# The last tile's low parts and the residual sum of a graph layer, shared out anew

## The edit

In the last window the letters of the eight places become P D G G D P G D; before they were P G G D G P G G. And the residual is summed in another order, in every chunk: x + 0.1 h first, without waiting for the turning back, and then 0.9 times the product turned back is added.

```diff
+    LAST = len(WINDOW) - 1
...
-    KIND = [KINDS[k] for k in K_OF]
+
+    LAST_KINDS = "PDGGDPGD"
+    KIND = [KINDS[k] if v < LAST else LAST_KINDS[g] for (v, g), k in zip(ORDER, K_OF)]
...
-            def add_residual(u):
+            def sum_residual(u):
                 dve.wait_ge(res_loaded, 64 * (u + 1))
-                dve.wait_ge(turned_back, u + 1)
-                nc.vector.scalar_tensor_tensor(out=back[:, u % 2, :], in0=back[:, u % 2, :], scalar=1.0 - ALPHA,
-                                               in1=x_res[:, :], op0=ALU.mult, op1=ALU.add).then_inc(res_summed, 1)
+                nc.vector.scalar_tensor_tensor(out=x_res[:, :], in0=h_res[:, :], scalar=ALPHA, in1=x_res[:, :],
+                                               op0=ALU.mult, op1=ALU.add).then_inc(res_summed, 1)
 
             def write_out(u):
                 dve.wait_ge(res_summed, u + 1)
-                nc.vector.scalar_tensor_tensor(out=out_sb[:, :], in0=h_res[:, :], scalar=ALPHA, in1=back[:, u % 2, :],
-                                               op0=ALU.mult, op1=ALU.add).then_inc(out_ready, 1)
+                dve.wait_ge(turned_back, u + 1)
+                nc.vector.scalar_tensor_tensor(out=out_sb[:, :], in0=back[:, u % 2, :], scalar=1.0 - ALPHA,
+                                               in1=x_res[:, :], op0=ALU.mult, op1=ALU.add).then_inc(out_ready, 1)
...
-                        add_residual(u)
+                        sum_residual(u)
```

## What the kernel has to compute

```python
h = maximum(layernorm(x, axis=-1), 0)       # x: (8192, 128) float32
out = x + (1 - 0.1) * (adj @ h) + 0.1 * L0_gnn_h   # adj: (8192, 8192) float32
```

## Baseline

| what | value |
|---|---|
| median of three runs | 810.53 us |
| profiled execution: its time, its span | 809.0 us, 807.2 us |
| TensorE busy | 772.2 us (96%) |
| GpSimd busy | 729.9 us (90%) |
| VectorE busy | 721.6 us (89%) |
| ScalarE busy | 436.6 us (54%) |
| DMA, mean over the span | 354 GB/s |

### Its profile

The page is one execution under the profiler, slowest core; times in us unless marked ns, Lnnn a source line. Parts: engine busy times, 40 slices in busy tenths (PEclk is TensorE's granted clock), DMA queues, the critical chain, the costliest instruction groups (busy, mean ns, idle before and its releaser), DMA issues.

```text
span 807.2 us, 8482 instructions
## 1 busy us (share of the span) xinstructions
PE 772.2 (96%) x2880; PEld 539.3 (67%) x2880; DVE 721.6 (89%) x782; ACT 436.6 (54%) x496; POOL 729.9 (90%) x353
## 2 busy tenths in 40 slices
PE   2789999999999999999999999999999999999997
PEld 0456766676767767776776676766776767776675
DVE  4689999999899988989898999899998989899894
ACT  3447767665554554545554555555555465455553
POOL 2579899799998999989999999989989999999996
PEclk9699999999999999999999999999999999999999
DMA  9999999999999999999999999999999999999970
GB/s 270 346 362 363 351 364 364 331 363 364 368 374 375 377 376 373 374 370 373 367 372 374 375 373 373 368 370 369 368 373 371 373 368 374 364 366 374 371 266 13
DMA packets 151595, 285.77 MB, mean 354 GB/s; under 512 B 6144, under 2 KB 16384, under 8 KB 151552
## 3 DMA queue, kind: packets, MB, share of 16 engines
q1 hardware_dynamic: 75776, 142.62, 50.9%
q10 hardware_dynamic: 75776, 142.62, 50.8%
HBM read 281.02 MB, written 4.19 MB: 353 GB/s over the span
## 4 chain that ended last, share of the span: by engine, by line
DMA 39%; DVE 24%; PE 20%; issue 7%; POOL 5%; ACTq 3%; ACT 2%; DVEq 0%; POOLq 0%
DMA adj_sb<-in_adj_dram 35%; DVE raw_t L442 11%; DVE plain_t L442 5%; PE acc L508 5%; POOL a_lo L277 5%; PE acc L517 5%; PE acc L531 5%; PE acc L522 5%; DMA h_plain<-in_x_dram 3%; DVE a_lo L450 3%; ACT a_hi L329 2%; ACTq L180 2%; DVE turned L442 1%; DVE back L457 1%; DVE acc_sb L462 1%
## 5 line engine op out<-in xcount | busy, mean ns | idle before, releaser
L277 POOL TENSOR_TENSOR a_lo<-raw_t,a_hi 128x1024 fp32r<-128x1024 f32 x304 | 720.6, 2411 | 56.7 <-ACT a_hi L329 55.9
L329 ACT CAST a_hi<-raw_t 128x1024 fp32r<-128x1024 f32 x304 | 316.3, 1050 | 275.8 <-DVE raw_t L442 240.9
L442 DVE STREAM_TRANSPOSE raw_t<-adj_sb 128x1024 f32<-128x1024 f32 x304 | 362.1, 1216 | 5.3 <-PE acc L531 3.7
L517 PE MATMUL acc<-a_hi,h_hi 128*128 128x512 f32 x768 | 266.0, 428 | 11.2 <-ACT a_hi L329 11.0
L531 PE MATMUL acc<-a_lo,h_hi 128*128 128x512 f32 x768 | 264.7, 426 | 0.0
L508 PE MATMUL acc<-plain_t,h_plain 128*128 128x512 f32 x512 | 245.7, 603 | 11.9 <-DVE plain_t L442 11.9
L522 PE MATMUL acc<-a_hi,h_lo 128*128 128x512 f32 x768 | 240.9, 395 | 6.6 <-DVE h_lo L412 6.6
L442 DVE STREAM_TRANSPOSE plain_t<-adj_sb 128x1024 f32<-128x1024 f32 x128 | 156.6, 1223 | 46.1 <-DMA adj_sb<-in_adj_dram 45.9
L517 PEld LDWEIGHTS acc<-a_hi,h_hi 128*128 128x128 f32 x768 | 142.4, 189 | 74.6 <-ACT a_hi L329 27.5
L531 PEld LDWEIGHTS acc<-a_lo,h_hi 128*128 128x128 f32 x768 | 145.1, 189 | 58.2 <-issue 28.7
L522 PEld LDWEIGHTS acc<-a_hi,h_lo 128*128 128x128 f32 x768 | 144.6, 189 | 42.0 <-DVE h_lo L412 9.3
(11 more groups left out here) (22 smaller groups left out, 46.6 us busy)
## 6 DMA issues: line engine op xcount, KB each, us to landing
adj_sb<-in_adj_dram SPq DMA_DIRECT2D x126, 1024.0 KB, 16.6
adj_sb<-in_adj_dram ACTq DMA_DIRECT2D x126, 1024.0 KB, 20.5
x_res<-in_x_dram SPq DMA_DIRECT2D x16, 128.0 KB, 11.5
h_res<-in_L_gnn_h_dram SPq DMA_DIRECT2D x16, 128.0 KB, 11.8
x_res<-in_x_dram ACTq DMA_DIRECT2D x16, 128.0 KB, 10.8
h_res<-in_L_gnn_h_dram ACTq DMA_DIRECT2D x16, 128.0 KB, 13.0
out_dram<-acc_sb SPq DMA_DIRECT2D x16, 128.0 KB, 11.9
out_dram<-acc_sb ACTq DMA_DIRECT2D x16, 128.0 KB, 15.8
```

The source lines that it names most:

```text
L277: nc.gpsimd.tensor_tensor(a_lo[:, i % RAW_RING, :, :], raw_t[:, i % RAW_RING, :, :], a_hi[:, i % HIGH_RING, :, :].bitcast(fp32), ALU.subtr ...
L329: nc.scalar.copy(a_hi[:, i % HIGH_RING, :, :], raw).then_inc(a_hi_ready, 1)
L442: nc.vector.transpose(to.rearrange("p t (j r) -> p t j r", r=QUAD), blocks).then_inc(pair_turned, 1)
L517: nc.tensor.matmul(acc[:, u % ACC_RING, :], h_hi[:, k, i, :], a_hi[:, slot, i, :], start=(k == 0 and i == 0), stop=False)
```

## On the chip

New time over old: 1.012, so slower.

The changed kernel takes 823.04 us (median), the kernel before 811.04 us with the runs taken beside it. The ratio is 1.012, with a 95% interval of 1.0061 to 1.0179. One of the four runs of the changed kernel, at 833.0 us, fell in a slower state of the chip; it counts in the median, but not in the ratio. The changed kernel is slower, by about 1.2%.

The account below looks back on a forecast made before the run. TensorE, busy 96% of the span, was taken to set the end. New shares were worth about nothing and the moved sum 0.7 us: 810.5 - 0.7 = 809.8 us, range 806.0 to 811.8 us.

Parts of the forecast that it names:

- The step that failed: In the fifteen chunks before the last, the two reordered sums cost the same VectorE time while TensorE is the limit.
- some 3 us ahead of TensorE at the end: Last pair: split at 795.93 us, its matmul starts at 798.89 us, so VectorE's work precedes TensorE's need.
- The rival named in the prediction: Last tile: VectorE's extra parts wait for a ring slot, last pair some 3 us later, TensorE starves 2 us; 812 us.
- this half: New shares in the last tile: two more VectorE low parts of 1.20 us each, TensorE's end unmoved; worth about nothing.
- The gain at the end: Behind the last turning back, one of two sums moves into VectorE's earlier idle time; 0.7 us off, once.

## Looking back

### Why the prediction was wrong

The prediction was 809.8 us, a gain of 0.7 us; measured were 823.04 us, against 811.04 us before. The main cause is one instruction. The new sum x + 0.1 h reads both its inputs from SBUF, and when GpSimd is already reading SBUF for a low part the sum has to wait inside VectorE: the 16 sums took 31.3 us in place of the 10.8 us of the sums they replaced, single ones 6.3 and 6.6 us. With the new order of the sums alone the kernel was slower by 1.6% (0.9 to 2.2%). With one of the two inputs read from PSUM in 15 of the 16 chunks, and place, waits and shape as in the changed kernel, the sum took 657 ns and the kernel 812.96 us, a ratio of 1.0019 (0.9995 to 1.0044). And with GpSimd's low parts near the sum replaced by memsets, which write and read nothing, the sum with both inputs in SBUF took 650 ns in the median, 681 ns at most.

The step that failed is the sentence that, in the fifteen chunks before the last, the two sums "cost the same VectorE time while TensorE is the limit". It priced the new sum by the rows of the old ones, 0.71 and 0.69 us, as if an instruction of the same operation and shape cost the same wherever its operands lie. Each of the old sums read the PSUM tile that TensorE had turned back; the diff takes this tile out of the early sum and puts `h_res` in its place. GpSimd was busy for 90% of the span with subtractions that read two SBUF tiles, so the new sum was nearly sure to meet one; of the 16 only the last, behind GpSimd's final low part, met none. The Trainium skill states what such a meeting means, on the page SBUF — State Buffer, section "Who interferes with whom": a VectorE instruction with two SBUF inputs contends with a GpSimd instruction that reads SBUF, not with one that only writes it. The traces agree on both halves: 1958 ns in the mean beside reads; beside memsets 650 ns in the median, with no memset lengthened.

The second half of the failed step is that TensorE did not stay the limit. The prediction had VectorE some 3 us ahead of TensorE at the end, and that was about right as a measure of what the pipeline swallows. Sums of 1.3 us were absorbed; in the kernel with the new order alone no gap on TensorE follows the seven sums of this length late in the run, and in the changed kernel none follows the sum of 2.55 us. Five sums of 6.3 to 8.2 us in the two traces were not. Without the 0.65 us that the sum itself takes, they waited 5.6 to 7.6 us, and TensorE stood still for 2.0 to 4.5 us behind each; 1.5 to 3.6 us of each wait were swallowed. The granted clock behind the longest gap of the changed kernel was 0.69 in the mean of 11 us, so a part of them ran at 1.2 in place of 2.4 GHz. In the changed kernel the sum of 6.63 us made its chunk 6.3 us longer than the same chunk before, and the one of 6.27 us made its chunk 4.4 us longer (51.1 us from write-out to write-out against 46.7 us). These two are 10.7 us of the 12.7 us by which the spans differ. The rest is shifts either way: 6.3 us later by chunk 5, 0.7 us caught up in chunk 7 and 3.6 us after chunk 8; what part of them is the spread between single executions, which is several microseconds for either kernel, stays open.

The rival named in the prediction, that VectorE's extra low parts in the last tile starve TensorE, for 812 us, is not what happened. With the new shares alone the ratio was 0.9978 (0.9945 to 1.0011), and from chunk 14's turning back to TensorE's last product there are 38.02 us without the new shares and 38.02 us with them. The reading that this half is worth nothing was right, because TensorE worked through the whole last tile without a gap.

The gain at the end was right, too. With one sum behind the turning back in place of two, the tail from TensorE's last product to the last sum is 2.21 us in place of 2.94 us, a gain of 0.73 us for a predicted 0.7 us. It is had once; the sum that was moved for it runs sixteen times, beside GpSimd's reads in nearly all of them.

The range, 806.0 to 811.8 us, was too narrow for the same reason: it allowed for the spread of the runs and for nothing unknown in an instruction whose operands had changed. A kernel slower by over 1%, which is what came, had been given a chance of 0.01.

### What to carry to other kernels

When a VectorE instruction with two inputs changes its operands, look up where each one lies before pricing it by a row of the old form: two SBUF inputs beside a GpSimd that is reading make a different instruction from one with an input in PSUM. Moving work off the last few microseconds helps once, but the moved instruction runs in every chunk; compare the gain at the end with its price in the steady state. This pipeline hid a sum of up to 2.55 us completely and passed on 2.0 to 4.5 us of a wait of 6 to 8 us, so look at the longest instance of a group, not only at its mean.

### What the runs showed of the hardware

The wait can outlast one GpSimd instruction by far. A low part takes about 2.4 us, but in the changed kernel a sum that began at 490.00 us took 6.27 us. The timeline around it:

```profile
483.93 11.78 POOL L280 TENSOR_TENSOR a_lo<-raw_t,a_hi 128x1024 fp32r<-128x1024 f32 x5
...
490.00 6.27 DVE L459 SCALAR_TENSOR_TENSOR x_res<-h_res,x_res 128x512 f32<-128x512 f32 x1
...
498.53 0.73 PE L520 MATMUL acc<-a_hi,h_hi 128*128 128x512 f32 x2 [2.00 <-ACT a_hi L332]
```

GpSimd's row ended at 495.71 us, the sum 0.56 us later; it let two low parts begin and end in front of it and only ran when GpSimd had nothing left to do. VectorE turned no pair in that time, and TensorE ran dry for 2.00 us. Other sums got in earlier, while GpSimd's row was still going on:

```profile
774.89 2.42 POOL L280 TENSOR_TENSOR a_lo<-raw_t,a_hi 128x1024 fp32r<-128x1024 f32 x1
...
776.55 1.30 DVE L459 SCALAR_TENSOR_TENSOR x_res<-h_res,x_res 128x512 f32<-128x512 f32 x1
...
777.25 2.85 POOL L280 TENSOR_TENSOR a_lo<-raw_t,a_hi 128x1024 fp32r<-128x1024 f32 x1
```

There the sum waited for the low part that was running, and the low part behind it took 2.85 us in place of the median of 2.41 us: GpSimd waited in its turn. In the changed kernel 13 of the 302 low parts took 2.83 to 2.89 us, each right behind or beside an early sum, and no other took more than 2.46 us. The Trainium skill, on the page SBUF — State Buffer, in the section "🔬 SBUF: two separate sides", says that whichever instruction starts first gets the shared ports for the whole instruction while the other fully blocks. The rows at 776.55 us agree; the one at 490.00 us shows that the blocked instruction does not always come next. What decides that was not tried.

VectorE's own low parts, which both kernels had all along, show the harmless case. They are the same subtraction as GpSimd's, but one of their inputs, `turned`, lies in PSUM:

```profile
L453 DVE TENSOR_TENSOR a_lo<-turned,a_hi x82: 1172/1185/1250, 26.4 to 810.1; 128x1024 fp32r<-128x1024 f32 x82
```

In the changed kernel 66 of these 82 ran wholly while GpSimd was at a low part, and none took more than 1250 ns.
